# q and k of later batches read back in 4 KB rows, 64 partitions a transfer, in two parts of four head pairs

## What was changed

q and k weights are permuted on the host so that the heads which lie next to one another in a partition of `stack` are next to one another in the DRAM copy too. A read-back is now 64 partitions with one row of 4 KB each, where it was 32 partitions with four rows of 2 KB. There are still eight of 256 KB a batch: four (q and k, even and odd heads) bring pairs 0, 1, 4 and 5, and four bring the others. `scores(b, 0)` waits for the first four, `scores(b, 2)` for the second four. Order in the queue: first part of q, of k, second part of q, of k.

```diff
+STACK_ORDER = [0, 2, 4, 6, 1, 3, 5, 7]
...
-        def stack_rows(b, t, first, j):
-
-            parts = qk_d[b % 2, t, first * HD:(first + 2) * HD].rearrange("x (i j) n -> j x i n", j=2)
-            return parts[j]
+        def stack_rows(b, t, part, j):
+
+            rows = qk_d[b % 2, t]
+            line = DC * S
+            row = P // HD * line
+            heads = P // HD // 4
+            return bass.AP(tensor=rows.tensor, offset=rows.offset + (P // HD // 2 * j + part * heads) * line,
+                           ap=[[t * HD * row, 2], [row, 2 * HD], [1, heads * line]])
...
                 if b >= 3:
-                    sp.wait_ge(s_stack[b % 2], 16 * 8 * ((b - 1) // 2))
+                    for landed in s_stack[b % 2]:
+                        sp.wait_ge(landed, 16 * 4 * ((b - 1) // 2))
...
-            def gather(b, t):
+            def gather(b, t, part):
 
                 sp.wait_ge(s_spill[t], 16 * (2 + t) * b)
                 if b >= 3:
                     sp.wait_ge(s_qk, H // 2 * (b - 1))
+                places = H // 4
                 for j in range(2):
-                    for half in range(2):
-                        first = half if t == 1 else 0
-                        at = 2 * HD * (2 * j + half)
-                        sp.dma_start(f32(stack[at:at + 2 * HD, b % 2, t]).rearrange("p (i c) n -> p i (c n)", c=DC), stack_rows(b, t, first, j)).then_inc(s_stack[b % 2], 16)
+                    rows = slice(4 * HD * j, 4 * HD * (j + 1))
+                    sp.dma_start(f32(stack[rows, b % 2, t, part * places:(part + 1) * places]).rearrange("p m n -> p (m n)"), stack_rows(b, t, part, j)).then_inc(s_stack[b % 2][part], 16)
...
-                    for t in range(2):
-                        gather(b + 1, t)
+                    for part in range(2):
+                        for t in range(2):
+                            gather(b + 1, t, part)
...
-                        pe.wait_ge(s_stack[b % 2], 16 * 8 * ((b + 1) // 2))
+                        pe.wait_ge(s_stack[b % 2][0], 16 * 4 * ((b + 1) // 2))
+                if pair == 2 and b >= 1:
+                    pe.wait_ge(s_stack[b % 2][1], 16 * 4 * ((b + 1) // 2))
...
-        feeds[n] = w.reshape(-1, DC, P // HD, HD).transpose(0, 1, 3, 2).reshape(w.shape)
+        feeds[n] = w.reshape(-1, DC, P // HD, HD)[:, :, STACK_ORDER].transpose(0, 1, 3, 2).reshape(w.shape)
```

More of the change, by code:

```diff
@@ L210, in attention_block_kernel @@
         gs_ps = bank[6][0:2 * R, S:S + R]
-        s_load = sem("s_load"); s_load_ada = sem("s_load_ada"); s_load_v = sem("s_load_v"); s_load_late = sem("s_load_late"); s_load_scr = sem("s_load_scr"); s_load_uv = sem("s_load_uv"); s_load_t = sem("s_load_t"); s_load_q = sem("s_load_q"); s_load_k = sem("s_load_k"); s_load_qkb = sem("s_load_qkb"); s_load_qk = sem("s_load_qk"); s_high = sem("s_high"); s_low = sem("s_low"); s_spill = [sem("s_spill_q"), sem("s_spill_k")]; s_stack = [sem("s_stack0"), sem("s_stack1")]; s_const = sem("s_const"); s_dve0 = sem("s_dve0"); s_red = sem("s_red"); s_sin = sem("s_sin"); s_emb = sem("s_emb")
+        s_load = sem("s_load"); s_load_ada = sem("s_load_ada"); s_load_v = sem("s_load_v"); s_load_late = sem("s_load_late"); s_load_scr = sem("s_load_scr"); s_load_uv = sem("s_load_uv"); s_load_t = sem("s_load_t"); s_load_q = sem("s_load_q"); s_load_k = sem("s_load_k"); s_load_qkb = sem("s_load_qkb"); s_load_qk = sem("s_load_qk"); s_high = sem("s_high"); s_low = sem("s_low"); s_spill = [sem("s_spill_q"), sem("s_spill_k")]; s_stack = [[sem(f"s_stack{i}_{part}") for part in range(2)] for i in range(2)]; s_const = sem("s_const"); s_dve0 = sem("s_dve0"); s_red = sem("s_red"); s_sin = sem("s_sin"); s_emb = sem("s_emb")
         s_act0 = sem("s_act0"); s_adaps = sem("s_adaps");
```

## The computation

```python
emb = jax.nn.silu(_sin_emb(timestep)) @ W_ada + b_ada
scale, shift = jnp.split(emb[:, None, :], 2, axis=-1)
x = _ln(src) * (1.0 + scale) + shift
q = (x @ Wq + bq).reshape(B, S, N_HEAD, HEAD_DIM).transpose(0, 2, 1, 3)
k = (x @ Wk + bk).reshape(B, S, N_HEAD, HEAD_DIM).transpose(0, 2, 1, 3)
v = (x @ Wv + bv).reshape(B, S, N_HEAD, HEAD_DIM).transpose(0, 2, 1, 3)
scores = jnp.einsum('bhqd,bhkd->bhqk', q / math.sqrt(HEAD_DIM), k)
scores = scores + attention_bias
scores = jnp.where(src_mask, -jnp.inf, scores.astype(jnp.float32))
probs = jax.nn.softmax(scores, axis=-1).astype(v.dtype)
ctx = jnp.einsum('bhqk,bhkd->bhqd', probs, v)
ctx = ctx.transpose(0, 2, 1, 3).reshape(B, S, D)
x = x + (ctx @ Wo + bo)
h = _ln(x) * g2 + beta2
ff = _gelu2(h @ W1 + b1) @ W2 + b2
...
U_o = gram_schmidt(U)
V_o = gram_schmidt(V)
basis = U_o @ V_o.T
...
return hidden_states + strength * response
```

## Baseline

| | |
|---|---|
| time, median of 3 | 263.55 us (261.86 to 264.29) |
| the profiled execution's own time | 261.85 us |
| its span, slowest core (core 3) | 260.1 us |
| spans of the 8 cores | 250.8 to 260.1 us |
| mean granted TensorE clock, core 3 | 0.919 |
| PE busy / VectorE / ScalarE / GpSimd | 81% / 58% / 54% / 42% |
| chain that ended last, by engine | PE 43%, POOL 15%, DMA 12%, DVE 11%, issue 7%, ACT 6%, SPq 5% |
| chain, by line | DMA stack<-qk_d 8%, SPq L318 4%, DMA qk_d<-qk_high 2% |
| read-backs (stack<-qk_d) | 24 of 256 KB, median 7.1 us from issue to landing (4.2 to 11.2) |
| score matmuls from `stack` (L1302) | 96, busy 12.9 us, idle before them 8.0 us, ended by the read-backs |

### Its profile

How to read it: one execution, slowest core, us unless ns; L and a number is a source line. 1 busy time by engine, 2 the same in 40 slices (tenths; PEclk the granted TensorE clock), 3 DMA queues, 4 the chain that set the end, 5 groups by cost and what they waited for, 6 DMA issues and landing times.

```text
span 260.1 us, 4684 instructions; the slowest of 8 cores (250.8 to 260.1 us)
## 1 busy us (share of the span) xinstructions
PE 211.9 (81%) x1507; PEld 163.5 (63%) x1507; DVE 151.2 (58%) x520; ACT 139.3 (54%) x325; POOL 109.5 (42%) x308
## 2 busy tenths in 40 slices
PE   6699699993997987897959978667748989997962
PEld 6686467652675646574627645447638969997951
DVE  0545646572676354856444588736567677786453
ACT  1201335384785096683493876774854665666220
POOL 1220354368562377553374377778386400100000
PEclk9959958999799799999897999999995999999796
DMA  5699994689953999824899920000000000000011
GB/s 115 190 250 298 314 296 167 199 175 231 349 172 142 198 196 336 284 83 137 191 227 356 240 34 0 0 3 3 0 1 1 3 0 1 12 31 17 26 40 40
DMA packets 32456, 34.82 MB, mean 134 GB/s; under 512 B 5200, under 2 KB 26928, under 8 KB 32432
## 3 DMA queue, kind: packets, MB, share of 16 engines
q1 hardware_dynamic: 31584, 34.00, 47.8%
q10 hardware_dynamic: 848, 0.53, 0.9%
HBM read 29.54 MB, written 4.98 MB: 133 GB/s over the span
## 4 chain that ended last, share of the span: by engine, by line
PE 43%; POOL 15%; DMA 12%; DVE 11%; issue 7%; ACT 6%; SPq 5%; ACTq 0%; DVEq 0%; POOLq 0%
PE bank L1536 10%; DMA stack<-qk_d 8%; PE bank L1368 6%; PE bank L1523 5%; PE bank L1317 4%; SPq L318 4%; POOL gd L398 3%; DMA frq<-in_freqs 3%; PE bank L1288 2%; POOL gab L404 2%; PE bank L1302 2%; PE bank L1342 2%; POOL gtmp L414 2%; PE bank L1378 2%; DMA qk_d<-qk_high 2%
## 5 line engine op out<-in xcount | busy, mean ns | idle before, releaser
L1026 ACT ACTIVATE ring<-ring,nmax 128x256 f32<-128x256 f32 x128 | 56.4, 503 | 21.0 <-DVE nmax L630 20.8
L630 DVE CUSTOM_DVE_ANT_0 ring<-bank,ring 128x256 f32<-128x256 f32 x128 | 46.7, 407 | 16.3 <-PE bank L1302 13.6
L1317 PE MATMUL bank<-ident,ring 128*128 128x128 f32 x256 | 42.0, 291 | 5.3 <-ACT pT L1031 3.0
L1031 ACT ACTIVATE pT<-bank 128x512 f32<-128x512 f32 x52 | 30.6, 591 | 21.4 <-PE bank L1317 21.2
L1317 PEld LDWEIGHTS bank<-ident,ring 128*128 128x128 f32 x256 | 29.3, 146 | 17.2 <-ACT pT L1031 6.0
L398 POOL TENSOR_TENSOR gd<-grow,expo 64x1 f32<-64x1 f32 x32 | 18.6, 581 | 47.1 <-DVE grow L543 46.9
L1288 PE MATMUL bank<-maskb,identb 128*128 128x512 bf16 x64 | 20.5, 404 | 6.2 <-DVE nmax L630 6.1
L1523 PE MATMUL bank<-hT_parts,w_high 128*128 128x256 f32 x128 | 24.1, 287 | 1.5 <-DVE hT_parts L756 1.5
L1536 PE MATMUL bank<-w_high,gT_high 128*128 128x256 f32 x64 | 20.2, 315 | 2.8 <-DVE w_rest L749 2.8
L1523 PEld LDWEIGHTS bank<-hT_parts,w_high 128*128 128x128 f32 x128 | 19.5, 188 | 2.7 <-DVE hT_parts L756 1.9
L1077 ACT ACTIVATE work<-bank,b1t 128x256 f32<-128x256 f32 x32 | 13.4, 472 | 13.1 <-PE bank L1523 9.3
(11 more groups left out here) (173 smaller groups left out, 442.6 us busy)
## 6 DMA issues: line engine op xcount, KB each, us to landing
ring<-in_fside SPq DMA_DIRECT2D x16, 1024.0 KB, 11.8
stack<-qk_d SPq DMA_DIRECT2D x24, 256.0 KB, 7.1
qk_d<-qk_high SPq DMA_DIRECT2D x9, 256.0 KB, 2.2
w<-in_W SPq DMA_DIRECT2D x2, 1024.0 KB, 12.9
qk_d<-qk_low SPq DMA_DIRECT2D x6, 256.0 KB, 2.2
xt<-in_x SPq DMA_DIRECT2D x4, 256.0 KB, 8.4
out<-pT SPq DMA_DIRECT2D x4, 256.0 KB, 2.2
wada<-in_W_ada ACTq DMA_DIRECT2D x1, 512.0 KB, 7.3
```

The lines of the kernel that those rows point to most:

```text
L630: nc.vector.tensor_tensor_reduce(out=v, in0=score_ps[h % HG][:, qt], in1=v, scale=-1.0, scalar=ROW_MAX_NEG, op0=ALU.add, op1=ALU.min, accu ...
L1026: nc.scalar.activation(v, v, ACT.Exp, bias=nmax[:, b % 2, h, qt:qt + 1], scale=-1.0).then_inc(s_exp, 1)
L1031: nc.scalar.activation(pT[:, h % (2 * HG)], tp_ps[h % 2], ACT.Copy).then_inc(s_pta, 1)
L1317: ins = nc.tensor.transpose(tp_ps[h % 2][:, kt, qt * P:(qt + 1) * P], ring[:, slot, qt, h % CH, kt * P:(kt + 1) * P], ident[:])
```

## Measured

Run time went up by 29.9%.

| | before | after |
|---|---|---|
| time, median | 262.71 us (261.59 to 264.29, 4 runs) | 340.95 us (339.83 to 342.94, 4 runs) |
| ratio to before | | 1.299 (95% interval 1.2915 to 1.3065) |
| span of the profiled core | 260.1 us | 341.1 us |
| spans of the 8 cores | 250.8 to 260.1 us | 333.1 to 341.1 us |
| mean granted TensorE clock of that core | 0.919 | 0.813 |

The account below looks back on a forecast made before the run. The prediction took TensorE's in-order stream with short waits to bound the attention stage, 8.0 us of them for read-backs. Gaining about two thirds gave 263.55 - 5.3 = 258.2 us, range 254.8 to 262.5.

Parts of the forecast that it names:

- The bound of the kernel before: Attention stage: TensorE's in-order stream, with read-back waits of 4.4, 1.2 and 2.4 us at first scores of batches 1 to 3.
- Now four transfers of 256 KB suffice: Batch 1's first scores: half the bytes needed, landing at about 56 us, before TensorE comes at about 59.4.
- about two thirds of the 8.0 us: Whole kernel: 5.3 us of the read-back waits gained at the end, as not all of 5 to 8 us reaches it.
- Longer rows, half as many, should at worst cost nothing: Read-backs of q and k: the new row shape was claimed to add no time at worst.
- If landing goes with bytes: Batch 1's first four read-backs: in at about 48.1 + 7.9 = 56 us; the alternative was 61.7, saving 2.1 us.
- The way to the slower side: Read-backs: one-row transfers on 64 partitions slower, TensorE also waits at pair 2; about 1 us a batch, 267 us; slower chance 0.05.

## Looking back

### Why the prediction was wrong

The main cause of the 30% is the shape in which the new read-back walks DRAM. Its outer dimension is 2, and with it each transfer ran on 2 of the core's 16 DMA engines: the DMA share stood at 0.13 and the rate at 48 to 51 GB/s while only read-backs were in flight, against 0.90 and 204 GB/s in the kernel before. With an outer dimension of 16 and the same bytes, row length, partitions and waits the kernel took 258.99 us, where the kernel before, run beside it, took 265.09; with 4 it took 285.43 us (one run) at a share of 0.25; with 2, 340.95 us. The kernels with 16 and 4 also read other feature rows, so they tell of time and not of the result. Another one reads the right rows, in transfers cut in two, each with 32 rows outermost on 32 partitions, and took 261.70 us; so it is not the rows read.

The Trainium skill, "DMA: Bandwidth & Descriptors", section "Why a DMA increments its semaphore by 16 and not by 1", states the rule behind it: the number of engines is the largest up to 16 that divides the slowest dimension of both sides of the transfer. By that rule 2, 4, 16 and 32 outermost, against 64 or 32 partitions, give 2, 4, 16 and 16 engines; the shares of 0.13 and 0.25 and the small-packet counts of the runs agree. The same page's "Rules for kernel authors" warns of an outermost dimension below 16, with a leading zero-stride one as the example. The read-back of q had that very form; the one of k had a step of 16 rows, and the share of 0.13 held through both windows of read-backs, 50 to 60 and 60 to 70 us.

How 2 engines become 78 us: a batch's read-backs are 8 x 256 KB = 2.1 MB, at 50 GB/s some 42 us by estimate. Those of batch 1 took 47.9 us from the first issue to the last landing (46.87 to 94.77), the last part beside bias loads; before they took 15.7. TensorE needs the first of them some 12 us after the first issue. Its waits for them went from 8.0 to 76.6 us, 68.6 us more. Its matmuls were busy 221.3 us against 211.9, 9.4 us more, with a mean granted clock of 0.813 in place of 0.919. From 75 to 94 us, after the first long wait and with the second in it, the clock averaged 0.68 of 2.4 GHz, between the two levels of 1.2 and 2.4 GHz; the 96 score matmuls took 15.6 us over the whole kernel and 12.9 before. The waits and the matmuls together give 78.0 of the 81.0 us between the two profiled spans.

Point by point:

- **The bound of the kernel before, three waits of TensorE for the read-backs, 8.0 us in all: right.** With 16 outermost and the new split of the wait, these waits are gone, and batch 1's first scores start at 59.21 us, where the prediction had TensorE arrive at 59.4; before, they started at 63.83.
- **"Now four transfers of 256 KB suffice" and "about two thirds of the 8.0 us" gained: the mechanism is there, but it is about half of the gain.** The version with 16 outermost gained 6.1 us by medians (265.09 to 258.99, ratio 0.9742), against the 5.3 forecast; the one cut in two, which computes the reference, gained 3.4 (261.70, ratio 0.9852). With 16 outermost and pair 0 waiting for all eight again, waits of 3.3 and 2.4 us came back and 262.18 us were measured: 3.2 us of the 6.1 go with the split wait. The other 2.9 came with the new transfers, to which the prediction gave no gain. The intervals of these ratios overlap, so the shares are rough.
- **"Longer rows, half as many, should at worst cost nothing": this is the step that failed.** As to length it held, since with 16 outermost the same 4 KB rows were no slower. But the prediction carried the old transfer's rate over to a new access pattern and judged that pattern by row length and partitions alone. Its outermost count was in the diff, 2 where it had been 32. "If landing goes with bytes" had the first four in 7.9 us after the first issue; they took 24.9 us (46.87 to 71.76), as the number of engines was not the same.
- **The way to the slower side named the right thing, 64-partition transfers that move slower and a second wait at pair 2, and mis-sized it.** It had the first four land when all eight had before, 15.7 us after the first issue, and priced the whole at 1 us a batch. They took 24.9 us, and TensorE waited 23 to 28 us a batch. Nor are the 64 partitions at fault: with 16 outermost they were fast.
- **That a slow transfer holds its queue was left out.** In batch 1 the eight issues took 26.2 us of SyncE after the change and 6.0 before, so the next bias loads were issued from 73.1 us on where it had been 54.2. The prediction had the change act on the three waits and nothing else.

### What to carry to other kernels

Before a DMA's cost is carried over from a row of the old trace, compare the outermost dimension of both sides, not only bytes and row length: a hand-written pattern that puts a short repeat or block count outermost can leave most DMA engines idle, as 2 and 4 did here. In this profile it showed as a DMA share stuck at 0.13 or 0.25, which is 2 or 4 of 16, while TensorE waited, and as fewer small packets. Cutting the transfer at the short dimension took twice the issues here and still beat the kernel before by 1.5% (ratio 0.9852, 0.9801 to 0.9903).

### What the runs showed of the hardware

- Two engines moved 48 to 51 GB/s of read-backs (about 25 GB/s each), four 78 GB/s (about 20 each). The rate per engine fell as more took part, and why was not tried.
- The packets under 512 B follow 16, 4 and 2 per read-back (5200, 4912, 4864 over 24 of them), so two pages of the profile set side by side tell how the number of engines changed.
- SyncE's issue of a DMA grew from 0.6 us to about 5 us when slow transfers stood ahead of it, so here the narrow transfers also delayed the wide ones behind them on the same queue.
